# Paired input products, filler products before them, and side work moved in a four-block graph network

### Which function is being tuned?

```
# block 0
deg = sum(adj, -1);  agg = adj @ x / max(deg, 1e-6)
x = norm(x + relu(concat(x, agg) @ W0.T))
# block 1
Ah = adj + I;  dh = rsqrt(sum(Ah, -1))
x = norm(x + relu((dh * Ah * dh) @ x @ K + bias))
# block 2: hypergraph convolution, H = (adj != 0), twice, with a layer norm
#          (gamma, beta) between; beta enters as the row beta @ W2.T
# block 3: three layers adj @ (x @ W) + b
```

### What was edited?

Four things are changed. The two input products become one job for each node tile, SX: the weight chunk holds W_agg and W_x side by side, so each pass has 512 columns (six passes a tile instead of twelve of 256). Eighteen matmuls on a block of ones, whose result is not used, stand ahead of them. The order of the transfers is changed, and `xT` and `adjT` lie in memory chunk by chunk instead of in long rows. VectorE adds the diagonal, makes the beta columns and splits the weight of block 1 before it reads the first degrees instead of after, and makes all of H after the norms; ScalarE's order follows. The beta row product moves from the end of L0 to the place between the last U job and L1's third job; its result is copied by ScalarE.

```diff
+WARM_UP = 18
-    job(*(("S0", g) for g in PAIRS))
-    job(*(("XW", g) for g in PAIRS))
+    job(*(("SX", t) for t in range(NT)))
     job(*(("L0", t) for t in range(NT)))
-    job(("beta", 0))
...
-    job(U_LABELS[4], ("L1", 2), ("L1", 3))
+    job(U_LABELS[4], ("beta", 0), ("L1", 2), ("L1", 3))
...
# SyncE
-            sp.dma_start(raw_weight(W_L0)[:, 0:F], weights[W_L0][:, 0:F]).then_inc(w_first_in, 16)
-            sp.dma_start(xT_raw[:, 0:F], xT[:, 0:F]).then_inc(xt_first_in, 16)
-            sp.dma_start(raw_weight(W_L0)[:, F:HALF], weights[W_L0][:, F:HALF]).then_inc(w_full[W_L0], 16)
-            sp.dma_start(xT_raw[:, F:HALF], xT[:, F:HALF]).then_inc(xt_full[0], 16)
+            sp.dma_start(xT_raw[:, 0:F], xT[0][:, 0:F]).then_inc(xt_first_in, 16)
+            load_weight(W_L0)
+            load_weight(W_L0 + 1)
+            sp.dma_start(xT_raw[:, F:HALF], xT[0][:, F:HALF]).then_inc(xt_full[0], 16)
             for q in range(1, 4):
-                load_xT(q)
-            load_weight(W_L0 + 1)
+                sp.dma_start(xT_raw[:, q * HALF:(q + 1) * HALF], xT[q]).then_inc(xt_full[q], 16)
             for h, m in ADJ:
-                sp.dma_start(adj_chunk(A_raw, h, m), adjT[P * m:P * (m + 1), HALF * h:HALF * (h + 1)]).then_inc(adjT_full[h, m], 16)
-            sp.dma_start(xres[:].rearrange("p (t c) -> p t c", t=NT), x.rearrange("(t p) c -> p t c", p=P)).then_inc(x_in, 16)
+                sp.dma_start(adj_chunk(A_raw, h, m), adjT[NT * h + m]).then_inc(adjT_full[h, m], 16)
             sp.dma_start(cols_sb[:], cols).then_inc(const_in, 16)
             sp.dma_start(eye_sb[:], eye).then_inc(const_in, 16)
             sp.dma_start(ytmp[:], diag).then_inc(diag_in, 16)
+            load_weight(W_L1)
+            sp.dma_start(xres[:].rearrange("p (t c) -> p t c", t=NT), x.rearrange("(t p) c -> p t c", p=P)).then_inc(x_in, 16)
             for i in W_BETA:
                 load_weight(i)
-            load_weight(W_L1)
...
# TensorE
+            def both_supports(t):
+                o = psum(("SX", t))
+                for f in range(FC):
+                    x_hi, x_lo = fm(Q_hi, Q_lo, t, f)
+                    w_hi, w_lo = weight(W_L0, f, HALF)
+                    if t == 0:
+                        pe.wait_ge(w_hi_done, f + 1)
+                    nc.tensor.matmul(o, x_hi, w_hi, start=f == 0, stop=False, skip_group_check=True)
+                    if t == 0:
+                        pe.wait_ge(first_split, 1)
+                    nc.tensor.matmul(o, x_lo, w_hi, start=False, stop=False, skip_group_check=True)
+                    if t == 0:
+                        pe.wait_ge(w_split, f + 1)
+                    mm = nc.tensor.matmul(o, x_hi, w_lo, start=False, stop=f == FC - 1, skip_group_check=True)
+                mm.then_inc(bank_done.sem, bank_done.one(("SX", t)))
+
+            pe.wait_ge(warm_made, 1)
+            for i in range(WARM_UP):
+                nc.tensor.matmul(banks[:, 7 * HALF:7 * HALF + F], P_hi[:, 0:P], P_hi[:, 0:F], start=True, stop=True, skip_group_check=True)
+            pe.wait_ge(first_hi, 1)
+            for t in range(NT):
+                if t == 1 or t > 1 and t % 2 == 0:
+                    pe.wait_ge(xt_split.sem, xt_split.at(t // 2))
+                both_supports(t)
...
-            beta_rows()            # was right after L0
...
             spread_T(U_LABELS[4], Q_hi, Q_lo, lambda m: None)
+            beta_rows()
             for g in (2, 3):
                 l1(g)
...
# VectorE, after L0's operands are split: the degrees, the norms and the diagonal
-            degrees(0)
-            x1_read(NORMS[0])
-            dve.wait_ge(x_in, 16)
-            x1_sum(NORMS[0])
-            moments(NORMS[0], False)
             dve.wait_ge(diag_in, 16)
             dve.wait_ge(const_in, 32)
             nc.vector.tensor_tensor(ytmp[...], ytmp[...], eye_sb[...], ALU.add).then_inc(diag_added, 1)
-            invert_degrees(0)
-            invert(NORMS[0])
-            apply(NORMS[0], [tile_(stage, t) for t in NORMS[0][1]])
             for j in range(HC):
                 nc.vector.tensor_scalar(beta_cols(j), ...).then_inc(beta_made, 1)
-            diag(0)
-            x1_split(NORMS[0])
             split_weight(W_L1)
...
-            for k in (1, 2):
+            for k, norm in enumerate(NORMS[:3]):
                 degrees(k)
...
+                if k != 1:
+                    diag(k // 2)
                 invert_degrees(k)
                 invert(norm)
                 apply(norm, [tile_(stage, t) for t in norm[1]])
-                make_h(k - 1)
                 x1_split(norm)
-            diag(1)
-            make_h(2)
-            dve.wait_ge(bank_done.sem, bank_done.at(("beta", 0)))
-            nc.vector.tensor_copy(betaW[:], psum(("beta", 0))[:, 0:F])...
-            for n in range(3, 6):
+            for n in range(6):
                 make_h(n)
```

More of the change, by code:

```diff
@@ L167, in read_labels @@
 def read_labels():
-    out = [("L0", t) for t in range(NT)] + [("beta", 0)]
+    out = [("L0", t) for t in range(NT)]
     out += [("L1", t) for t in range(NT)]
@@ L261, in build @@
         xw_copied = Signal(sem("xw_copied"), PAIRS)
+        beta_read = Signal(sem("beta_read"), [("beta", 0)])
         relu_ready = Signal(sem("relu_ready"), [("h", t) for t in range(NT)] + [("X%d" % k, h, f) for k in (1, 2) for h in range(2) for f in range(FC)])
@@ L292, in build @@
         x_in, diag_in, diag_added, diag_back, w_made, stored = (sem(n) for n in ("x_in", "diag_in", "diag_added", "diag_back", "w_made", "stored"))
-        w_first_in, xt_first_in, first_hi, first_split = (sem(n) for n in ("w_first_in", "xt_first_in", "first_hi", "first_split"))
-        dve_step = sem("dve_step")
+        xt_first_in, first_hi, first_split = (sem(n) for n in ("xt_first_in", "first_hi", "first_split"))
+        dve_step, warm_made = sem("dve_step"), sem("warm_made")
         def slot(i):
@@ L303, in reader @@
                 return split_ready, (kind, 2 * g + 1)
-            if kind == "XW":
-                return xw_copied, g
+            if kind == "SX":
+                return xw_copied, g // 2
             if kind in ("L1", "L2"):
@@ L309, in reader @@
                 return last_read, (kind, 2 * g + 1)
-            if kind in ("L0", "dn", "beta", "h", "y"):
+            if kind == "beta":
+                return beta_read, label
+            if kind in ("L0", "dn", "h", "y"):
                 return psum_read, label
@@ L362, in last_columns, with features_of @@
             return banks[:, HALF * first:HALF * (first + len(labels))].rearrange("p (k c) -> p k c", k=len(labels))[:, :, F]
+        def features_of(g, part):
+            i = place["SX", 2 * g]
+            return banks[:, HALF * i:HALF * (i + 2)].rearrange("p (t c) -> p t c", t=2)[:, :, F * part:F * (part + 1)]
         def job_result(label):
             if label[0] == "S0":
-                return split_tiles(psum(label))
+                return features_of(label[1], 0)
             if len(label) == 2:
@@ L404, in load_weight @@
                 sp.dma_start(raw_weight(i), weights[i]).then_inc(w_full[i], 16)
-            def load_xT(q):
-                sp.dma_start(xT_raw[:, q * HALF:(q + 1) * HALF], xT[:, q * HALF:(q + 1) * HALF]).then_inc(xt_full[q], 16)
-            sp.dma_start(raw_weight(W_L0)[:, 0:F], weights[W_L0][:, 0:F]).then_inc(w_first_in, 16)
-            sp.dma_start(xT_raw[:, 0:F], xT[:, 0:F]).then_inc(xt_first_in, 16)
-            sp.dma_start(raw_weight(W_L0)[:, F:HALF], weights[W_L0][:, F:HALF]).then_inc(w_full[W_L0], 16)
-            sp.dma_start(xT_raw[:, F:HALF], xT[:, F:HALF]).then_inc(xt_full[0], 16)
+            sp.dma_start(xT_raw[:, 0:F], xT[0][:, 0:F]).then_inc(xt_first_in, 16)
+            load_weight(W_L0)
+            load_weight(W_L0 + 1)
+            sp.dma_start(xT_raw[:, F:HALF], xT[0][:, F:HALF]).then_inc(xt_full[0], 16)
             for q in range(1, 4):
-                load_xT(q)
-            load_weight(W_L0 + 1)
+                sp.dma_start(xT_raw[:, q * HALF:(q + 1) * HALF], xT[q]).then_inc(xt_full[q], 16)
             for h, m in ADJ:
-                sp.dma_start(adj_chunk(A_raw, h, m), adjT[P * m:P * (m + 1), HALF * h:HALF * (h + 1)]).then_inc(adjT_full[h, m], 16)
-            sp.dma_start(xres[:].rearrange("p (t c) -> p t c", t=NT), x.rearrange("(t p) c -> p t c", p=P)).then_inc(x_in, 16)
+                sp.dma_start(adj_chunk(A_raw, h, m), adjT[NT * h + m]).then_inc(adjT_full[h, m], 16)
             sp.dma_start(cols_sb[:], cols).then_inc(const_in, 16)
@@ L487, in support @@
                     for f in range(FC):
[L488 to L495, removed]
                         last = i == 1 and f == FC - 1
@@ L534, in beta_rows @@
                 mm.then_inc(bank_done.sem, bank_done.one(label))
[L536 to L542, removed]
+            def both_supports(t):
[21 more added lines that the diff above has]
+                both_supports(t)
+            pe.wait_ge(const_made, 3)
```

(78 more changed lines are left out.)

### What does the profiler show before the change?

The page is one execution under the profiler, slowest core; times in us unless marked ns, Lnnn a source line. Parts: engine busy times, 40 slices in busy tenths (PEclk is TensorE's granted clock), DMA queues, the critical chain, the costliest instruction groups (busy, mean ns, idle before and its releaser), DMA issues.

```text
span 261.7 us, 4197 instructions; the slowest of 8 cores (258.4 to 261.7 us)
## 1 busy us (share of the span) xinstructions
PE 247.4 (95%) x1656; PEld 228.2 (87%) x1656; DVE 153.7 (59%) x407; ACT 82.1 (31%) x173; POOL 28.3 (11%) x38
## 2 busy tenths in 40 slices
PE   2599999998989999999999999999999999999993
PEld 2499999877979988888899999988888988899993
DVE  2467469998789785248883197987234411152344
ACT  4469204228121250115553032112038311240000
POOL 0000000000000000011245020244800000000120
PEclk9999999999999999999999999999999999999999
DMA  5999999500020000000000000000000000000112
GB/s 117 282 291 348 329 321 341 174 4 0 0 80 3 1 3 0 0 3 0 0 0 3 4 0 3 0 0 3 0 0 0 3 0 0 1 3 0 44 41 80
DMA packets 9556, 16.21 MB, mean 62 GB/s; under 512 B 960, under 2 KB 4672, under 8 KB 9536
## 3 DMA queue, kind: packets, MB, share of 16 engines
q1 hardware_dynamic: 9536, 15.94, 19.7%
HBM read 14.89 MB, written 1.05 MB: 61 GB/s over the span
## 4 chain that ended last, share of the span: by engine, by line
PE 82%; DVE 11%; DMA 3%; issue 2%; ACT 2%; SPq 1%; DVEq 0%; ACTq 0%
PE banks L453 63%; PE banks L663 6%; DMA xT_raw<-xT_dram 3%; PE banks L585 2%; PE banks L586 2%; PE banks L667 2%; DVE stats L989 2%; PE banks L518 1%; PE banks L519 1%; PE banks L520 1%; DVE xres L1021 1%; PE banks L639 1%; DVE stage L1095 1%; DVE Q_lo L939 1%; DVE stage L1084 1%
## 5 line engine op out<-in xcount | busy, mean ns | idle before, releaser
L453 PE MATMUL banks<-A_hi,slab 128*128 128x512 f32 x128 | 40.0, 391 | 0.0
L453 PEld LDWEIGHTS banks<-A_hi,slab 128*128 128x128 f32 x128 | 24.0, 188 | 5.5 <-DVE slab L937 0.3
L453 PE MATMUL banks<-W_hi,Q_hi 128*128 128x256 f32 x64 | 20.5, 321 | 7.9 <-DVE Q_lo L1062 4.6
L453 PE MATMUL banks<-A_lo,slab 128*128 128x512 f32 x64 | 24.9, 390 | 0.0
L760 ACT ACTIVATE std<-mv,eps 128x2 f32<-128x2 f32 (+2 forms) x24 | 7.1, 295 | 53.1 <-DVE mv L999 53.0
L453 PE MATMUL banks<-slab,A_hi 128*128 128x256 f32 x128 | 23.1, 283 | 0.0
L453 PEld LDWEIGHTS banks<-W_hi,Q_hi 128*128 128x128 f32 x64 | 13.7, 215 | 8.3 <-DVE Q_lo L1062 4.6
L1410 POOL TENSOR_SCALAR stage<-stage,negm,rstd 128x512 f32<-128x512 f32 x8 | 6.2, 769 | 131.2 <-DVE rstd L1014 131.2
L453 PEld LDWEIGHTS banks<-slab,A_hi 128*128 128x128 f32 x128 | 20.0, 192 | 0.0
L1410 POOL TENSOR_SCALAR xres<-ytmp,negm,rstd 128x256 f32<-128x256 f32 x14 | 10.7, 771 | 85.1 <-DVE rstd L1014 85.1
L453 PE MATMUL banks<-W_lo,Q_hi 128*128 128x256 f32 x64 | 19.7, 307 | 0.0
(11 more groups left out here) (155 smaller groups left out, 663.2 us busy)
## 6 DMA issues: line engine op xcount, KB each, us to landing
A_raw<-adjT_dram SPq DMA_DIRECT2D x16, 256.0 KB, 8.8
slab_raw<-adj_dram SPq DMA_DIRECT2D x8, 512.0 KB, 13.9
W_raw<-weights_dram SPq DMA_DIRECT2D x9, 256.0 KB, 14.4
xres<-x_dram SPq DMA_DIRECT2D x1, 1024.0 KB, 14.1
xT_raw<-xT_dram SPq DMA_DIRECT2D x3, 256.0 KB, 7.0
out_dram<-xres SPq DMA_DIRECT2D x3, 256.0 KB, 2.1
rows_sb<-rows_dram SPq DMA_DIRECT2D x1, 640.0 KB, 9.3
ytmp<-diag_dram SPq DMA_DIRECT2D x1, 512.0 KB, 8.1
```

What stands on the lines that cost most here:

```text
L453: mm = nc.tensor.matmul(o, s, v, start=(start and i == 0), stop=(stop and i == len(passes) - 1), skip_group_check=True)
```

### What were the times without the change?

| What | Value |
|---|---|
| Median time | 263.42 us |
| The profiled execution's own time | 263.49 us |
| Its span on the slowest core | 261.7 us (cores 258.4 to 261.7) |
| TensorE busy | 247.4 us, 95% of the span |
| VectorE busy | 153.7 us, 59% |
| ScalarE busy | 82.1 us, 31% |
| GpSimd busy | 28.3 us, 11% |
| Transfers | 16.21 MB, the most of it in the first 49 us |
| Chain that ended last | TensorE 82%, VectorE 11%, transfers 3% |

### Did it help?

New time over old: 0.983, so faster.

The changed kernel takes 258.82 us (median of 4 runs, 257.98 to 258.89) against 263.23 us for the kernel before in the same session: a ratio of 0.983 with a 95% interval of 0.9805 to 0.9855, 4.4 us faster. The time lies inside the range that was forecast; the forecast was 257.5 us.

The account below looks back on a forecast made before the run. The prediction took TensorE to bound the kernel where the change acts. Gains of 4.2 (products), 1.0 (beta) and 0.7 us (diagonal) sum to 5.9 us, giving 257.5 us, range 255.3 to 260.2 us.

Parts of the forecast that it names:

- The products, forecast 4.2 us: Input products at the start: run from about 6 to 17 or 18 us instead of to about 23; 4.2 us gained.
- stall of 3.25 us: In the input products: TensorE stops for `xT` after twelve of 96 passes; the other 84 start at 10.80 us.
- late fast rate: Input-product passes start only five to the microsecond until about 16 us, then nine, with granted clock 1.00 in both.
- The beta product, forecast 1.0 us: Beta's row product, costing 1.54 us ahead of U, moves into two waits of 1.0 us in all; 1.0 net gained.
- The diagonal, forecast 0.7 us: TensorE's 0.7 us wait for the diagonal goes, because diagonal, beta columns and weight leave the chain of norms.
- everything behind is TensorE's own work and moves forward whole: Stages behind the priced gains: only TensorE's work sets their time, so they start earlier by the full gain; no size of its own.

### Why was the prediction right in direction and optimistic in size?

**The main cause.** The changed kernel is 4.4 us faster mainly because the first aggregation starts earlier, at 18.9 instead of 23.2 us on the slowest core, and because VectorE keeps up with that. TensorE then reaches U, block 1's product of the adjacency with the normed rows, at 40.8 to 42.1 us instead of 44.4 to 47.6. VectorE has the norms and the diagonal ready there, since the chunked layout lands `x` and the diagonal blocks earlier and the side jobs left the chain of norms. The early start is worth little without the second part: with the old layout put back the first aggregation started as early (17.2 to 18.4 us), but TensorE waited up to 3.5 us for the norms ahead of U and the kernel took 262.55 us (ratio 0.998 to the kernel before). With the side jobs put back TensorE waited 2.4 to 3.3 us for the diagonal and the kernel took 262.02 us (ratio 0.996). The move of the beta product, which brings TensorE to U another 1.54 us earlier, is no part of the gain: with the product back in its old place the kernel took 257.96 us.

**The products, forecast 4.2 us.** The forecast priced the paired products, the filler and the new transfers together at 4.2 us. The slowest core of the profiled executions gained 4.3 us, but the median core only 2.2, so the match is partly luck. The forecast took its stall of 3.25 us and its late fast rate from the trace of one core, the worst of eight; the others had 0 to 3 us of stall. The mechanisms it named are there. Without the filler, the fast rate of passes began at 9.0 to 13.3 us instead of 8.1 to 9.1, the median core's first aggregation started 1.4 us later, and the kernel took 259.79 us (ratio 0.989, interval overlapping that of the full change). With the new layout alone the kernel before took 261.23 us (ratio 0.992) and its first aggregation started at 18.3 to 20.5 us. The pairing and the order of the transfers were not run alone, so their share is open. But the layout was credited with the wrong place: in the changed kernel the products end as early with the old layout, and what it buys there lies behind them. Pieces of 2 KB at pitches of 8 and 4 KB brought 113 and 182 GB/s where chunks brought 204 and 336, on the same core and in the same stretches.

The Trainium skill, page "DMA: Bandwidth & Descriptors", section "Latency and other measured facts", tells of copies between HBM tensors that run at half their rate when the rows lie at large power-of-two pitches, and advises to pad the pitch or to lay the tiles out contiguously; its measured pitches start at 512 KiB. This case's trace agrees in kind at far smaller ones, by the four rates above. Whether the pitch itself or only the scattered pieces cost the rate was not tried.

**The beta product, forecast 1.0 us.** This is the step that failed: the product "fills the two waits of 1.0 us in all" ahead of the third and fourth L1 jobs (L1 is U times the weight), "so the move gives 1.0 net". The kernel with the product back in its old place shows what the move did. It brought TensorE to U 1.54 us earlier, but to the first L1 job only 0.8 to 0.9 us earlier on most cores, because TensorE there waits 0.3 to 1.0 us for VectorE's second split of U. That wait is on all cores with the move and on none without it. Behind the first L1 job the kernel with the move needs 13.0 to 13.1 us to the edge products T instead of 11.8: the product filled the wait ahead of the third L1 job, but the one ahead of the fourth grew from 0.46 to 0.61 us. ScalarE copies the beta row, and stands waiting for it, ahead of the square root that VectorE's next norm needs. From the first aggregation to T it is 54.6 to 54.9 us with the move and 54.2 to 54.3 without it, so as written the move costs about 0.4 us. With that square root ahead of the copy the wait disappeared, third L1 job to T took 3.02 instead of 3.93 us, and the kernel 257.19 us; from the first aggregation to T it then took 53.7 to 53.8 us on seven of eight cores, and the move does gain, 0.5 us.

**The diagonal, forecast 0.7 us.** The wait went as said. With the beta product in its old place the stages from the first aggregation to T fall from 55.2 to 54.2 or 54.3 us, so this wait, with all else that changed in those stages, was worth 1.0 us, not 0.7. But "everything behind is TensorE's own work and moves forward whole" did not hold for the change as a whole: the first L1 job starts 20.5 us behind VectorE's first split of x1 on each of the eight cores, and so does it in the kernel without the filler and in the one with the old layout, so VectorE and ScalarE set that start and not TensorE. ScalarE's splits of the later weights hang on the last norm and end at 57.9 us, VectorE idles 0.58 us for the first U part behind them, and a part of H stands between its first and second split. Which of the two, the weights or that part of H, would have to move was read from the trace and not tried. As a price of the whole reordering of side jobs 0.7 us was much too small: since U starts 5.5 us earlier on the slowest core, the old order costs 2.4 to 3.3 us of waiting and half speed after it, 3.2 us in all (262.02 against 258.82).

**What the forecast left out.** The gap between the last edge product and the first product behind it is 0.12 us instead of 0.55, in a stage where the changed kernel opens a PSUM bank after the first products instead of before, an edit that the diff above leaves out. That is argued from the two traces and was not run alone. On the four cores of one die the clock was granted at 0.81 for some 5 us around the start of the first aggregation. That cost them 0.3 to 0.5 us up to U, but less waiting for VectorE ahead of L1 made up for it.

The forecast's sum was 5.9 us. On the slowest cores of the two profiled executions the start gave 4.3 us. Beta and the diagonal together gave 0.6 (from 55.2 to 54.6 us between the first aggregation and T) where 1.7 were forecast, and 0.6 us behind T was not forecast. That is 5.5 us between these two executions. The changed kernel's profiled one was 0.8 us faster than its median and that of the kernel before 0.3 us slower than its own, which leaves 4.4. In which stage the executions differ is not known.

### What carries over to other kernels?

When a stage is released by two engines, moving one forward is worth only the slack of the other: ask for every gain on the bounding engine where the other chain will then stand, because a wait of 0.7 us before may be one of 3 us after, and a gain of 1.5 us may shrink to 0.8 at the next wait. When work is moved into a wait, follow also the engine that reads its result: an in-order engine that waits for it holds up all that stands behind. And in a metric of the slowest core read the start of every core before pricing a stall seen on one.

### What did the runs show of the hardware that was not expected?

A layout of transposed inputs in long rows cost transfer rate while the transfer engines were nearly fully busy (113 GB/s at 84% busy), and more on some cores than on others: between 16 and 20 us four of eight cores got 181 to 200 GB/s, the others 247 to 337, and with the chunked layout all got 297 to 348.

TensorE's passes can start at about half the full rate while the granted clock reads 1.00: wide passes 0.43 us apart against 0.23, seen at the start of the program only. Of the two levels, 1.2 and 2.4 GHz, the spacing says the lower (512 columns in 0.43 us) and the record the upper. Later the record shows it: with the side jobs in the old order TensorE stood idle for 2.41 us on core 4, resumed, and 1.3 us later its passes went from 0.23 to 0.43 us apart, with a granted clock of 0.57 as the mean of 4 us, most of them at 1.2 GHz. It happened on seven of the eight cores of that run, and not on the eighth, whose wait was 2.55 us. With the old layout put back it happened on the five cores that waited 2.5 to 3.5 us ahead of U, and not on the three that waited 0.3 to 1.4. In two runs with the filler (the square root moved, the beta product moved back) one core of eight was granted 0.50 to 0.83 between 8 and 12 us, though it had waited only 0.3 to 1.0 us at a time before; its first aggregation started at 19.9 and 20.1 us, the latest of its run. So the filler does not make the start safe on every core.

With TensorE busy on all cores from 1.2 us on but for waits of up to 1.3 us, one die's four cores read 0.81 together between about 17 and 22 us and the other die's cores 1.00. It came in one of the eight profiled executions. The Trainium skill, page "TensorE: Matmul & The Clock Gate", Part 1, describes a limiter that takes a whole die to 13/16 of the clock, 81%, once three of its cores run dense matmuls, and holds it there while the load lasts. The die-wide 0.81 agrees, while the end of it after some 5 us, with the load unchanged, and the other die's 1.00 do not follow from it.
